# Compressed attention: query norm sums in four column groups, their halves added after the transposes, scale transposes ahead of the second scores, values two blocks side by side

**Profile.** The page is one execution under the profiler, slowest core; times in us unless marked ns, Lnnn a source line. Parts: engine busy times, 40 slices in busy tenths (PEclk is TensorE's granted clock), DMA queues, the critical chain, the costliest instruction groups (busy, mean ns, idle before and its releaser), DMA issues.

```text
span 250.1 us, 4472 instructions; the slowest of 8 cores (246.8 to 250.1 us)
## 1 busy us (share of the span) xinstructions
PE 223.9 (90%) x1826; PEld 162.6 (65%) x1831; DVE 141.0 (56%) x305; ACT 115.3 (46%) x214; POOL 52.7 (21%) x57
## 2 busy tenths in 40 slices
PE   2799899799999999899999979999999799988990
PEld 1443555467777766597665645878887698754980
DVE  1276568767657782456499484674523327624444
ACT  2023443445224552746467764546753464543450
POOL 1676146670000000000000000033430060391000
PEclk9999999999999999999999997999999999999997
DMA  6999930001999697000000000530000000000001
GB/s 168 266 357 310 355 114 4 1 0 63 313 280 334 261 322 280 3 0 1 3 1 4 3 0 0 207 142 1 3 0 0 0 3 3 1 3 0 0 0 42
DMA packets 3460, 24.06 MB, mean 96 GB/s; under 512 B 528, under 2 KB 1008, under 8 KB 2160
## 3 DMA queue, kind: packets, MB, share of 16 engines
q1 hardware_dynamic: 3440, 23.78, 29.1%
HBM read 23.50 MB, written 0.26 MB: 95 GB/s over the span
## 4 chain that ended last, share of the span: by engine, by line
PE 60%; DVE 21%; ACT 11%; DMA 3%; issue 3%; SPq 0%; DVEq 0%
PE ps L460 8%; PE ps L708 6%; PE ps L499 6%; PE ps L833 4%; PE ps L547 4%; PE ps L911 4%; PE ps L568 4%; DMA S<-in_x_k 3%; PE ps L720 3%; PE ps L876 2%; PE ps L844 2%; PE ps L449 2%; DVE kss L1295 2%; ACT S L1113 2%; DVE bst L1243 2%
## 5 line engine op out<-in xcount | busy, mean ns | idle before, releaser
L945 ACT ACTIVATE S<-ps 128x512 f32<-128x512 f32 x35 | 20.8, 594 | 41.5 <-PE ps L460 15.4
L388 POOL TENSOR_TENSOR S_r<-S,S_r 128x1024 fp32r<-128x1024 f32 x4 | 9.6, 2394 | 124.0 <-ACT S_r L1186 124.0
L460 PE MATMUL ps<-S,VT 128*64 128x256 f32 x256 | 33.0, 401 | 0.9 <-ACT VT L945 0.9
L460 PEld LDWEIGHTS ps<-S,VT 128*64 128x64 f32 x256 | 17.9, 142 | 12.1 <-issue 5.0
L708 PE MATMUL ps<-HL_r,S_r 128*128 128x256 f32 x136 | 18.2, 283 | 1.7 <-DVE OT L1454 0.9
L708 PEld LDWEIGHTS ps<-HL_r,S_r 128*128 128x128 f32 x136 | 16.9, 189 | 2.5 <-issue 1.4
L499 PE MATMUL ps<-first,S 128*128 128x256 f32 x64 | 15.0, 386 | 0.2 <-ACT first L949 0.2
L568 PE MATMUL ps<-S,PT 128*64 128x256 f32 x128 | 15.1, 383 | 0.0
L1264 DVE COPY S<-ps 128x512 f32<-128x512 f32 x13 | 8.9, 685 | 10.8 <-PE ps L460 10.7
L547 PEld LDWEIGHTS ps<-S 128*64 128x64 f32 x384 | 12.4, 137 | 3.7 <-issue 3.3
L547 PE MATMUL ps<-S 128*64 128x64 f32 (+1 forms) x384 | 14.0, 225 | 0.5 <-issue 0.3
(11 more groups left out here) (207 smaller groups left out, 430.4 us busy)
## 6 DMA issues: line engine op xcount, KB each, us to landing
S<-in_x_q SPq DMA_DIRECT2D x2, 2048.0 KB, 16.4
S<-in_x SPq DMA_DIRECT2D x1, 3072.0 KB, 14.0
S<-in_l_o SPq DMA_DIRECT2D x1, 3072.0 KB, 25.4
S<-in_x_o SPq DMA_DIRECT2D x2, 1024.0 KB, 15.2
S<-in_l_comp SPq DMA_DIRECT2D x1, 2048.0 KB, 14.2
S<-in_f SPq DMA_DIRECT2D x1, 2048.0 KB, 8.5
S<-in_x_k SPq DMA_DIRECT2D x2, 512.0 KB, 9.8
S<-in_x_v SPq DMA_DIRECT2D x1, 1024.0 KB, 13.4
```

The lines of the kernel that those rows point to most:

```text
L388: g.tensor_tensor(x1q_lo[:, :, cut], x1q_w[:, :, cut], x1q_hi[:, :, cut].bitcast(F32), ALU.subtract).then_inc(q1_wlo, 1)
L460: last = mm(ps[64 * l:64 * l + 64, b, j * D:(j + 1) * D], x, o_w[:, 2 * p + l, :], start=True, stop=True, skip_group_check=True)
L945: act_(dst, bank(b), ACT.Copy).then_inc(step_free[b], 1)
```

**Timings so far.**

- time, median of three runs: 251.22 us (250.34 to 251.85)
- profiled execution: its own time: 252.57 us
- its span, slowest core (core 2): 250.1 us
- spans of the eight cores: 246.8 to 250.1 us
- TensorE busy: 223.9 us, 90% of the span
- VectorE busy: 141.0 us, 56%
- ScalarE busy: 115.3 us, 46%
- chain that ended last, by engine: PE 60%, DVE 21%, ACT 11%
- one score block of a unit (L547, 32 products): 1.17 us
- scores times scale (L1533): 0.72 us

**Reference program.**

```python
def _L1_attn_ref(h, Wq_c, Wq_up, Wk, Wv, W_comp, q_norm_w, k_norm_w, sink, Wg, Wo):
    ...
    q = (h @ Wq_c @ Wq_up).reshape(b, t, H, D).transpose(0, 2, 1, 3)      # H = 16, D = 128
    q = rmsnorm(apply_partial_rope(q, cos, sin), q_norm_w)
    k_sw = rmsnorm(apply_partial_rope(h @ Wk, cos, sin), k_norm_w)
    v_sw = h @ Wv
    ck = rmsnorm(h.reshape(b, nb, M * HID) @ W_comp, k_norm_w)            # M = 16
    c_scores = jnp.einsum('bhtd,bnd->bhtn', q, ck) * scale
    c_out = attend(c_scores, valid[None, None], sink, ck, 'bhtn,bnd->bhtd')
    sw_scores = jnp.einsum('bhtd,bsd->bhts', q, k_sw) * scale
    sw_scores = CAP * jnp.tanh(sw_scores / CAP)
    sw_out = attend(sw_scores, sw_mask[None, None], sink, v_sw, 'bhts,bsd->bhtd')
    ao = (c_out + sw_out).transpose(0, 2, 1, 3).reshape(b, t, G, H // G * D)
    inter = jnp.einsum('btgf,gfi->btgi', ao, Wg)
    return inter.reshape(b, t, G * INTER) @ Wo
```

**Change tried.** The norm sums now use four column groups, one for each pair of feature half and head, and the four partial rows are not added by TensorE. ScalarE copies the raw sums (128 rows), TensorE transposes them right behind the scores of unit 0, VectorE adds the two halves while it reduces them into rq, and ScalarE applies Ln and Exp to the small rq. The scores of unit 1 follow the transposes, and the window's values come after them, two sequences side by side in two column groups. Their copy moves behind the second scaling on VectorE. The copy of the folded values ("v1", 4, 1) goes from VectorE to ScalarE, behind the exp of unit 0, and those of ("v1", 5, 0) and ("vt1", 3) move from ahead of the tanh and exp of unit 1 to behind them.

```diff
@@ -518,16 +518,16 @@
                     pe.wait_ge(y_read, 4)
                 for i in range(2):
                     for a in range(2):
-                        last = mm(ps[32 * a:32 * a + 32, scale_bank(2), 0:CN], picks[:, i, 3 - u:35 - u], SQ1[:, u % 2, i, a, :],
-                                  start=u == 0 and i == 0, stop=u == NU - 1 and i == 1, skip_group_check=True)
+                        g = 2 * i + a
+                        last = mm(ps[32 * g:32 * g + 32, scale_bank(2), 0:CN], picks[:, i, 3 - u:35 - u], SQ1[:, u % 2, i, a, :],
+                                  start=u == 0, stop=u == NU - 1, skip_group_check=True)
                 last.then_inc(q_sum, 1)
 
             def query_scales(n):
 
-                m = (P, P, 64)[n]
                 pe.wait_ge(r_row, n + 1)
                 for t in range(NT):
-                    last = pe.transpose(ps[:, scale_bank(n), t * P:t * P + m], rrows[n][0:m, t * P:(t + 1) * P], ident[0:m, 0:m])
+                    last = pe.transpose(ps[:, scale_bank(n), t * P:(t + 1) * P], rrows[n][:, t * P:(t + 1) * P], ident)
                 last.then_inc(r_T, 1)
 
             def score(U, u, b, w, keys, masked=False):
@@ -767,10 +767,9 @@
             def values3():
 
                 at = step("va", 0)
-                for b in range(CB):
-                    for k in range(KD):
-                        last = mm(ps[0:64, at, b * P:(b + 1) * P], XT[:, k, b * T:(b + 1) * T], v1_w[:, k, :], start=k == 0, stop=k == 1,
-                                  skip_group_check=True)
+                for b, k in ((0, 0), (1, 0), (0, 1), (1, 1), (2, 0), (3, 0), (2, 1), (3, 1)):
+                    last = mm(ps[64 * (b % 2):64 * (b % 2) + 64, at, b // 2 * P:(b // 2 + 1) * P], XT[:, k, b * T:(b + 1) * T],
+                              v1_w[:, k, :], start=k == 0, stop=k == 1, skip_group_check=True)
                 last.then_inc(step_mm, 1)
 
             def rope_pair(u):
@@ -815,8 +814,9 @@
             values_out("v1", 4, 0, x1o_w, 2, True)
             turned_sums(NU - 1)
             score3(0)
+            query_scales(2)
+            score3(1)
             values3()
-            score3(1)
 
             def group_product(u):
 
@@ -845,7 +845,6 @@
                                   start=u == 0 and half == 0 and t == 0, stop=u == NU - 1 and half == KD - 1, skip_group_check=True)
                 last.then_inc(y_done if u == NU - 1 else U3.o_done, 1)
 
-            query_scales(2)
             values_out("v1", 4, 1, x1o_w, 2, True)
             values_out("v1", 5, 0, x1o_w, 2, True)
             turned1(3)
@@ -959,11 +958,18 @@
                 step_copy(VO[:, p, 2 * half:2 * half + 2, :].rearrange("p b n -> p (b n)"), (vo, p, half))
 
             def q_scales(n, scale, bias):
-                m = (P, P, 64)[n]
-                act.wait_ge(q_sum, (NU // 2, NU, 2 * NU)[n])
-                act_(rrows[n][0:m], ps[0:m, scale_bank(n), 0:CN], ACT.Ln, scale=scale, bias=bias[0:m]).then_inc(r_ln, 1)
+                act.wait_ge(q_sum, (NU // 2, NU)[n])
+                act_(rrows[n], ps[:, scale_bank(n), 0:CN], ACT.Ln, scale=scale, bias=bias).then_inc(r_ln, 1)
                 act.wait_ge(r_ln, n + 1)
-                act_(rrows[n][0:m], rrows[n][0:m], ACT.Exp, scale=-0.5).then_inc(r_row, 1)
+                act_(rrows[n], rrows[n], ACT.Exp, scale=-0.5).then_inc(r_row, 1)
+
+            def turned_scales():
+                act.wait_ge(q_sum, 2 * NU)
+                act_(rrows[2], ps[:, scale_bank(2), 0:CN], ACT.Copy).then_inc(r_row, 1)
+                act.wait_ge(r_rq, 3)
+                act_(rq[:], rq[:], ACT.Ln, bias=eps6b).then_inc(r_ln, 1)
+                act.wait_ge(r_ln, 3)
+                act_(rq[:], rq[:], ACT.Exp, scale=-0.5).then_inc(r_scale, 1)
 
 
             act.preload_act_table_set("natural_log_exp_and_others")
@@ -1141,10 +1147,10 @@
                 plain_copy(u)
                 turned_squares(u)
             values_copy("v1", 4, 0)
-            q_scales(2, 1.0, eps6b)
+            turned_scales()
             act.preload_act_table_set("exp_and_others")
 
-            def exp3(u):
+            def exp3(u, beside=None):
 
                 act.wait_ge(U3.s_free, u + 1)
                 sw = E[:, u % 2, :, 0:T]
@@ -1155,13 +1161,18 @@
                         h = 4 * u + 2 * q + l
                         x = E[:, u % 2, 4 * q:4 * q + 4, 0:T].rearrange("p (t l) k -> p l t k", l=2)[:, l]
                         act_(x, x, ACT.Exp, scale=50.0, bias=sinkneg[:, h:h + 1]).then_inc(U3.exp, 1)
+                if beside:
+                    beside()
                 act.wait_ge(U3.cz, u + 1)
                 act_(cb[:, u % 2], cb[:, u % 2], ACT.Exp).then_inc(U3.cexp, 1)
 
+            def first_values():
+                values_copy("v1", 5, 0)
+                turned1(3)
+
             exp3(0)
-            values_copy("v1", 5, 0)
-            turned1(3)
-            exp3(1)
+            values_copy("v1", 4, 1)
+            exp3(1, first_values)
             for u in range(NU):
                 act.wait_ge(U3.t_done, u + 1)
                 if u >= 1:
@@ -1403,18 +1414,25 @@
                 tt(e, e, over(rs[:], T), ALU.mult).then_inc(U.p_ready, 1)
 
             def query_scales(n):
-                units = (slice(0, NU // 2), slice(NU // 2, NU), slice(0, NU))[n]
+                units = (slice(0, NU // 2), slice(NU // 2, NU))[n]
                 v.wait_ge(r_T, n + 1)
                 for t in range(NT):
-                    if n < 2:
-                        row = ps[:, scale_bank(n), t * P:(t + 1) * P].rearrange("p (q l r) -> p r q l", q=2, l=2)
-                    else:
-                        row = ps[:, scale_bank(n), t * P:t * P + 64].rearrange("p (l q r) -> p r q l", q=2, l=2)
-                    cp = v.tensor_copy(rq[:].rearrange("p u (q t l) -> p u q t l", q=2, t=NT)[:, units, :, t, :], row[:, units])
+                    cp = v.tensor_copy(rq[:].rearrange("p u (q t l) -> p u q t l", q=2, t=NT)[:, units, :, t, :],
+                                       ps[:, scale_bank(n), t * P:(t + 1) * P].rearrange("p (q l r) -> p r q l", q=2, l=2)[:, units])
                     if t == 0:
                         order.then(cp)
                 cp.then_inc(r_rq, 1)
                 v.wait_ge(r_rq, n + 1)
+
+            def turned_sums():
+                v.wait_ge(r_T, 3)
+                for t in range(NT):
+                    parts = ps[:, scale_bank(2), t * P:(t + 1) * P].rearrange("p (i l q r) -> p r q l i", i=2, l=2, q=2)[:, 0:NU]
+                    added = red(rq[:].rearrange("p u (q t l) -> p u q t l", q=2, t=NT)[:, :, :, t, :], parts, AX.X, ALU.add)
+                    if t == 0:
+                        order.then(added)
+                added.then_inc(r_rq, 1)
+                v.wait_ge(r_scale, 1)
 
             for i in range(NP - 1):
                 b = step_wait(("q0", i))
@@ -1514,9 +1532,7 @@
                 v.tensor_copy(keysS[lower], keysT[upper]).then_inc(l_keys, 1)
             rotate(2)
             rotate(3)
-            b = step_wait(("va", 0))
-            v.tensor_copy(vals[0:T, :, :].rearrange("p b n -> p (b n)"), ps[0:T, b, :]).then_inc(step_free[b], 1)
-            query_scales(2)
+            turned_sums()
             v.wait_ge(const_a, 1)
 
             def out_copy3(u):
@@ -1569,9 +1585,13 @@
                 v.tensor_copy(VT[:, u % 2, :], bank(7)).then_inc(g_cp, 1)
 
             front3(0)
-            values_copy("v1", 4, 1)
             compressed3(0)
             front3(1)
+            b = step_wait(("va", 0))
+            for j in range(2):
+                cp = v.tensor_copy(vals[0:T].rearrange("p (i j) n -> p j i n", j=2)[:, j],
+                                   ps[64 * j:64 * j + 64, b, 0:CN].rearrange("p (i n) -> p i n", n=HD))
+            cp.then_inc(step_free[b], 1)
             back3(0)
             compressed3(1)
             values_copy("v1", 5, 1)
```

More of the change, by code:

```diff
@@ L244, in build @@
         k_sq, k_red, k_ln, k_rs, k_norm = (sem("k_" + n) for n in ("sq", "red", "ln", "rs", "norm"))
-        q_sq, q_sum, r_ln, r_row, r_T, r_rq = (sem(n) for n in ("q_sq", "q_sum", "r_ln", "r_row", "r_T", "r_rq"))
+        q_sq, q_sum, r_ln, r_row, r_T, r_rq, r_scale = (sem(n) for n in ("q_sq", "q_sum", "r_ln", "r_row", "r_T", "r_rq", "r_scale"))
         rope_done, plain_done, rot_read = sem("rope_done"), sem("plain_done"), sem("rot_read")
```

**Estimate beforehand.** The softmax of unit 0 was taken as the wait that ends last, TensorE bounding the rest. Gain 1.4 less 0.3 leaves 1.1 us, 2.6 if the low clock vanishes; 1.6 taken: 249.6 us, 8 in 10 between 248.3 and 250.9.

**Effect.** The edit saved 1.1% of the run time.

The changed kernel takes 248.53 us (median) against 250.78 us for the kernel before beside it: a ratio of 0.989, 95% interval 0.985 to 0.993, so about 2.8 us faster (1.7 to 3.8). The ratio is that of the mean times; the two medians lie 2.25 us apart. One of the six runs of the changed kernel (263.39 us) fell into a slower state, in which two cores ran at a lower clock throughout, and is not in the ratio. The profiled execution has its slowest core at 246.8 us; the eight spans are 244.7 to 246.8 us, where they were 246.8 to 250.1 us.

What follows compares the result with a forecast made beforehand.

Steps and rivals of the forecast that it cites:

- The scales come about 2 us earlier, and tanh 1.4 us, because the table load comes out of hiding: Unit 0's softmax: scales some 2 us earlier; the table load (1.28 us), no longer hidden, leaves tanh 1.4 us earlier.
- About 0.3 us goes back: At TensorE, the copy of the turned values now waits behind unit 1's exps, costing about 0.3 us.
- mostly hidden behind VectorE's rotation: Norm sums, 1.06 us a unit: perhaps 0.4 us less each, a saving mostly hidden behind VectorE's rotation.
- The low clock may vanish: Slowest core, behind 1.86 us of TensorE idle: clock 0.50 for some 3.5 us, about 1.5 us lost, may vanish.
- The strongest way to a slower time: Late copies stop TensorE longer, low clock on every core: costs 1.1 us gained plus 1.5, about 251.8 us; slower 0.06.

**Why the prediction was right in kind and short in size.**

The prediction was 249.6 us, in a range of 248.3 to 250.9 us, a gain of 1.6 us against the 251.22 us that it started from. The time is 248.53 us, inside the range near its lower end, and the gain against the kernel run beside it is about 2.8 us (ratio 0.989, interval 0.985 to 0.993). The main cause of the gain is TensorE's order: the transposes of the query scales ahead of the second scores and the values, with the copies moved to suit. With that order and the moved copies alone, and every operation in its old form, the kernel took 248.54 us (0.989); with only TensorE's old order put back into the full change it took 251.32 us (1.001).

- **The scales come about 2 us earlier, and tanh 1.4 us, because the table load comes out of hiding: right.** On the slowest cores the scales were complete 4.53 us behind the start of the first scores before and 2.61 us after. Tanh moved from 5.33 to 3.92 us behind it on all eight cores, and the transposes of the probabilities from 9.94 to 8.53 us: 1.41 us. The load of 1.28 us starts 0.02 us behind the small Exp, and tanh right behind it. With the new order alone, where Ln and Exp stay ahead of the transposes, the load stayed hidden and tanh started at 2.65 us. The Trainium skill, "ScalarE: Activation LUTs", section "What ACT_TABLE_LOAD costs", gives about 1.28 us for the load, and the trace agrees; the drain of about 1.38 us that it adds is not seen here.

- **"About 0.3 us goes back" because the copy of the turned values waits behind the exps of unit 1: wrong, nothing went back.** That copy ended at 149.68 us, the transposes of the probabilities at 150.01, and the folded block started 0.99 us behind the transposes' start, before and after alike. The prediction gave no working for its 0.3 us; the wait it names did not occur. The two copies behind those exps are listed with 0.57 and 0.58 us and start 0.48 us apart (148.62 and 149.10), so they overlap by 0.09 us. The same section of the Trainium skill says that ACTIVATEs back to back overlap by some 93 ns, and the trace agrees.

- **The cheaper norm sums are "mostly hidden behind VectorE's rotation": wrong, 0.42 us were not.** The size of the saving was right (0.4 expected, 0.42 measured), the overlap was not, and the sum had it at nothing. TensorE's first scores wait only for the rotation of unit 0, which was long done: they started at 140.42 us, while VectorE was still in the last rotation, until 140.64. What stands before them on TensorE is the last sum, and it starts behind ScalarE's last square. It took 1.06 us in two column groups and 0.64 us in four, and the way from the turned queries to the first scores fell from 14.79 to 14.37 us on every core. With the sums left in two groups and only the order new, it stayed 14.79. Only the last of the four sums counts so: up to its start the two kernels keep step. The Trainium skill, "TensorE: Matmul & The Clock Gate", section "Part 3: Packing small matmuls — row/col tiling", has small products run at the same time when each has column groups of its own; the trace agrees, with 0.64 us for four groups against 1.06 for two.

- **The low clock may vanish, worth 1.5 us on the slowest core, weighed at a third: the mechanism right, the weight too small.** In the profile before, three of eight cores ran at 0.50, the 1.2 GHz level, behind 1.9 us without work on TensorE, and lost 1.6 us each; after, none did. With the idle time of the kernel before filled with unused products, and nothing else changed, no core showed it and the kernel took 250.24 us, 1.0 us less (ratio 0.996, 0.993 to 0.999). The metric takes the slowest of eight cores, so a loss on a few of them is nearly always part of it. The cores' mean clocks in the other runs say the same: a core that dropped shows 0.986 or 0.987 in the profile before, and in 15 of the 18 runs of the kernel before that took 250 to 253 us at least one core stood at 0.987 or less (27 of 144 cores in all). With the idle time filled none of 80 cores did, and none of 40 with the full change. The sum had 0.5 us for this.

- **The cheaper values:** worth nothing in time. With the old form put back the kernel took 248.36 us.

The sum as it measured: 1.41 + 0.42 us on every core, and about 1.0 us of clock, 2.8 us; the prediction had 1.4 − 0.3 + 0.5 = 1.6. What failed is three terms of the sum, all too low; the main one, 1.4 us from the order, held. The clock term was mis-sized most: 0.5 us, and the filled idle time gave 1.0 (0.3 to 1.7 by its interval). The cheaper norm sums were put at nothing, by an overlap that does not exist, and gave 0.42. The late copies were charged 0.3, for a wait that did not come, and cost nothing. That the time still lay in the range is owed to the range's width, which had room for the whole 1.5 us of clock.

The strongest way to a slower time, late copies that hold TensorE up and lower its clock on every core, did not come about: TensorE's two waits, 0.49 and 0.67 us, were together shorter than the one of 1.86 us before. The 251.8 us given for that way does not follow from its own terms: without the gain, and with another 1.5 us lost, 251.22 becomes 252.7.

The full change and the new order alone end level: 14.37 + 8.53 = 22.90 us against 14.79 + 8.00 = 22.79 us from the turned queries to the transposes. What the four column groups give (0.42 us), the small Ln and Exp behind the transposes and the table load behind them take back (0.53 us). The four column groups with their late Ln and Exp were thus worth nothing here.

**What to carry to other kernels.**

Before making an operation cheaper, look at what stands between a ready operand and the engine that will use it: here two blocks of work that nobody waited for, 1.8 and 1.2 us on TensorE, stood ahead of 0.3 us of transposes on which the whole softmax waited. Count as prior to an instruction only what its own waits name and what stands before it on its own engine; the first scores did not wait for the last rotation, and so a sum that looked hidden was not. When an idle time of TensorE is followed by a lower clock on some cores, price it by the slowest of all cores, not by one core's odds.

**What the runs showed of the hardware.**

The same idle time has two outcomes. Busy times of the kernel before, in the same execution: TensorE stood idle for 1.87 us on core 0 and 1.86 us on core 2, and the stretch shown, 148.98 to 150.45, has no matmul on either. From 151.50 to 153.50 core 0 was granted the full clock, core 2 half of it (0.50).

```profile
core 0: us, PE busy (x) PEld busy (x) DVE busy (x) ACT busy (x) POOL busy (x), PEclk, DMA share, GB/s
148.98:150.45 1.47, 0.00 (x0) 0.00 (x0) 1.47 (x7) 1.44 (x5) 0.00 (x0) 1.00 0.00 0
...
151.50:153.50 2.00, 2.00 (x20) 1.16 (x20) 0.45 (x1) 1.73 (x3) 0.00 (x0) 1.00 0.00 0
...
core 2: us, PE busy (x) PEld busy (x) DVE busy (x) ACT busy (x) POOL busy (x), PEclk, DMA share, GB/s
148.98:150.45 1.47, 0.00 (x0) 0.00 (x0) 1.47 (x8) 1.44 (x5) 0.00 (x0) 1.00 0.00 0
```

In the profiled executions the drop came on three of eight cores behind 1.9 us of idle time, on five of eight behind 2.3 us, and on none of the 32 cores of the other four kernels, which waited at most 0.7 us at a time or not at all. How many cores fall differs from run to run. It started with the transposes on cores 1 and 7 (1.70 us instead of 0.99) and a microsecond later on core 2. Why one core falls and its neighbour does not, these runs leave open.

Apart from that the program repeats itself closely: the sections of 8.5 to 35 us that a change does not touch agree within 0.04 us on eight cores and across kernels. Nearly all the rest of the spread between the cores' spans comes from the first 17 us, most of it from when the first weights arrive (7.8 to 10.2 us in all profiles); from there to the first turned queries all 48 cores took 109.2 to 109.4 us.
